# Linear attention on one core: 65-column products, masking on ScalarE and GpSimd, state products moved ahead

### What is the reference?

```python
H, HD, FD, EPS = 16, 64, 64, 1e-12
def feature_map(t, K):
    f = einsum('hdf,bhld->bhlf', K, t)
    feats = concatenate([softmax(f, -1), softmax(-f, -1)], -1)
    return maximum(feats, EPS)
q, k, v = heads(x @ Wq), heads(x @ Wk), heads(x @ Wv)
qf, kf = feature_map(q, Kq), feature_map(k, Kk)
kv = cumsum(kf[:, :, :, None, :] * v[..., None], axis=2)
o = einsum('bhlf,bhldf->bhld', qf, kv)
z = einsum('bhlf,bhlf->bhl', qf, cumsum(kf, axis=2)) + EPS
y = (o / z[..., None]) -> [b, l, H * HD]
x = x + y @ Wo
```

### What was edited?

The three sets of products that take values or state as their moving operand read 65 columns (`DV`) of it and not 128. Scores are copied out of `psD` by ScalarE, and GpSimd then sets what lies above the diagonal to zero in place with `affine_select`; the tile `upper` is gone. The products for the state come ahead of scores times values, on TensorE and on VectorE. The two buffers of `psD` are waited for by two semaphores, one for each engine that empties them. GpSimd's two scalings of a tile are placed separately in its order.

```diff
@@ -1022,14 +1022,10 @@
 
                 @block.gpsimd
                 def _(pool):
-                    sc, adds = Tally(), Tally()
-                    nc.gpsimd.memset(atT[:, 0, :], 1.0).then_inc(ones_set, 1)
+                    sc, adds, masks = Tally(), Tally(), Tally()
                     nc.gpsimd.memset(v1[:], 1.0).then_inc(l_setup, 1)
                     nc.gpsimd.memset(state[:], 0.0).then_inc(l_setup, 1)
-                    pool.wait_ge(ones_set, 1)
-                    nc.gpsimd.affine_select(out=upper[:], in_=atT[:, 0, :], compare_op=ALU.is_ge, fill=0.0, base=0,
-                                            pattern=[[1, P]], channel_multiplier=-1).then_inc(l_setup, 1)
-                    pool.wait_ge(l_setup, 3)
+                    pool.wait_ge(l_setup, 2)
...
-                    def scale(t):
-
-                        for s in range(2):
-                            f = feat[:, t % 2, s].rearrange("p h g f -> p (h g) f")
-                            pool.wait_ge(summed, sc.step())
-                            nc.gpsimd.tensor_tensor(f, f, den[:, t % 2, s].unsqueeze(2).broadcast_to([P, 2 * H1, FD]), ALU.mult
-                                                    ).then_inc(scaled, 1)
+                    def scale(t, s):
+
+                        f = feat[:, t % 2, s].rearrange("p h g f -> p (h g) f")
+                        pool.wait_ge(summed, sc.step())
+                        nc.gpsimd.tensor_tensor(f, f, den[:, t % 2, s].unsqueeze(2).broadcast_to([P, 2 * H1, FD]), ALU.mult
+                                                ).then_inc(scaled, 1)
+
+                    def mask(n):
+
+                        pool.wait_ge(a_by_act, masks.step())
+                        half = atT[:, n * HH:(n + 1) * HH, :]
+                        nc.gpsimd.affine_select(out=half, in_=half, compare_op=ALU.is_ge, fill=0.0, base=0,
+                                                pattern=[[0, HH], [1, P]], channel_multiplier=-1).then_inc(masked, 1)
 
                             combine(0, t)
-                        scale(0)
+                        scale(0, 0)
+                        scale(0, 1)
                         combine(0, AHEAD + 1)
-                        scale(1)
+                        scale(1, 0)
 
                     def batch(b, last):
                         for t in range(NT):
+                            mask(0)
+                            mask(1)
+                            if not last or t + AHEAD - 1 < NT:
+                                scale(t + AHEAD - 1, 1)
                             if not last or t + AHEAD + 2 < NT:
                                 combine(b, t + AHEAD + 2)
                             if not last or t + AHEAD < NT:
-                                scale(t + AHEAD)
+                                scale(t + AHEAD, 0)
...
                 @block.tensor
                 def _(pe):
                     A_, T_, W_, f_, r_ = Tally(), Tally(), Tally(), Tally(), Tally()
-
-                    def a_take():
-                        pe.wait_ge(a_free, A_.step())
+                    by_dve, by_act, ats = Tally(), Tally(), Tally()
+                    before_last, states = [None, None], [0]
+
+                    def a_take(act_empties=False):
+
+                        if before_last[0] is not None:
+                            free, count = before_last[0]
+                            pe.wait_ge(free, count)
+                        before_last[0] = before_last[1]
+                        if act_empties:
+                            before_last[1] = (a_by_act, by_act.step())
+                        else:
+                            before_last[1] = (a_by_dve, by_dve.step())
+                        A_.step()
                         return psD[:, (A_.pos - 1) % 2, :]
                     def a_give(ins):
@@ -1083,7 +1101,7 @@
 
                     def a_all(but=0):
 
-                        pe.wait_ge(a_free, A_.now() + 2 - but)
+                        pe.wait_ge(a_by_dve, by_dve.now() - but)
...
-                    pe.wait_ge(l_setup, 3)
-
-                    def wide(heads, hh):
-
-
-                        return heads.rearrange("p h c -> p (h c)")[:, hh * DV:hh * DV + P]
+                    pe.wait_ge(l_setup, 2)
...
                             for n in range(2):
-                                ps = a_take()
+                                ps = a_take(True)
                                 t_all(0 if n else T_HALF)
...
@@ -1177,30 +1190,32 @@
                                 project(t + AHEAD, 0)
                             for n in range(2):
                                 ps = a_take()
-                                if n == 0:
-                                    a_all(1 + more)
                                 for hh in range(n * HH, (n + 1) * HH):
                                     c = (hh - n * HH) * P
-                                    last = nc.tensor.matmul(ps[:, c:c + P], atT[:, hh, :], wide(v1[:, k], hh),
+                                    last = nc.tensor.matmul(ps[:, c:c + DV], feat[:, k, 1, hh].rearrange("p g f -> p (g f)"),
+                                                            v1[:, k, hh, :], start=True, stop=True)
+                                a_give(last)
+                            state_next = by_dve.now()
+                            for n in range(2):
+                                ps = a_take()
+                                pe.wait_ge(masked, ats.step())
+                                if n == 0:
+                                    pe.wait_ge(a_by_dve, states[0])
+                                for hh in range(n * HH, (n + 1) * HH):
+                                    c = (hh - n * HH) * P
+                                    last = nc.tensor.matmul(ps[:, c:c + DV], atT[:, hh, :], v1[:, k, hh, :],
                                                             start=True, stop=t == 0)
                                     if t > 0:
-                                        last = nc.tensor.matmul(ps[:, c:c + P], qfT[:, hh, :], wide(state[:, k], hh),
+                                        last = nc.tensor.matmul(ps[:, c:c + DV], qfT[:, hh, :], state[:, k, hh, :],
                                                                 start=False, stop=True)
                                 a_give(last)
                             if turns:
                                 turn(t + AHEAD + 1)
-
-                            for n in range(2):
-                                ps = a_take()
-                                for hh in range(n * HH, (n + 1) * HH):
-                                    c = (hh - n * HH) * P
-                                    last = nc.tensor.matmul(ps[:, c:c + P], feat[:, k, 1, hh].rearrange("p g f -> p (g f)"),
-                                                            wide(v1[:, k], hh), start=True, stop=True)
-                                a_give(last)
+                            states[0] = state_next
                             if more:
                                 project(t + AHEAD, 1)
                                 values(t + AHEAD)
-                            a_all(2 + more)
+                            a_all(more)
...
                                     nc.scalar.copy(to[:, h0:h0 + 4, :], ps.rearrange("p (h t) -> p h t", t=P)).then_inc(t_free, 1)
+                            for n in range(2):
+                                act.wait_ge(a_full, A_.step())
+                                nc.scalar.copy(atT[:, n * HH:(n + 1) * HH, :],
+                                               psD[:, (A_.pos - 1) % 2, :].rearrange("p (h t) -> p h t", t=P)).then_inc(a_by_act, 1)
+                            A_.step(4 + 2 * more)
                             if turns:
...
 
                     def a_done(ins):
-                        ins.then_inc(a_free, 1)
-
-                    dve.sem_inc(a_free, 2)
...
@@ -1364,17 +1385,21 @@
                             more, turns = not end or t + AHEAD < NT, not end or t + AHEAD + 1 < NT
                             if turns:
                                 rows_of(b, t + AHEAD + 1)
-                            for n in range(2):
-                                ps = a_get()
-                                a_done(nc.vector.tensor_tensor(atT[:, n * HH:(n + 1) * HH, :], ps.rearrange("p (h t) -> p h t", t=P),
-                                                               upper[:].unsqueeze(1).broadcast_to([P, HH, P]), ALU.mult))
+                            A_.step(2)
                             if more:
                                 shift(t + AHEAD, 0)
                             if turns:
                                 normal(b, t + AHEAD + 1)
+                            if not end or t + AHEAD - 1 < NT:
+                                sums(t + AHEAD - 1, 1)
                             for n in range(2):
-                                if n == 0 and (not end or t + AHEAD - 1 < NT):
```

(33 more changed lines are left out.)

### What did one profiled run look like?

How to read it: one execution, slowest core, us unless ns; L and a number is a source line. 1 busy time by engine, 2 the same in 40 slices (tenths; PEclk the granted TensorE clock), 3 DMA queues, 4 the chain that set the end, 5 groups by cost and what they waited for, 6 DMA issues and landing times. The chain is left out here.

```text
span 2185.0 us, 28216 instructions
## 1 busy us (share of the span) xinstructions
PE 1682.9 (77%) x11077; PEld 1104.2 (51%) x11077; DVE 1489.1 (68%) x2323; ACT 829.4 (38%) x1410; POOL 533.3 (24%) x378
## 2 busy tenths in 40 slices
PE   2688877787787872753388988889889898899777
PEld 1233333333233321543177777777777777778522
DVE  3677678777867736321778888888888888887232
ACT  0154544445354560100244434444334444343222
POOL 4001100110010110474223333333333233332000
PEclk9799998999999995755699999999999999999877
DMA  2515202110310001454000000000000000000000
GB/s 84 126 40 161 44 15 77 29 22 15 82 41 19 1 1 33 106 121 99 5 5 11 11 11 10 6 11 11 11 11 6 11 11 11 6 1 1 4 19 19
DMA packets 91728, 71.41 MB, mean 33 GB/s; under 512 B 26545, under 2 KB 84274, under 8 KB 89298
## 3 DMA queue, kind: packets, MB, share of 16 engines
q1 hardware_dynamic: 85458, 64.43, 11.2%
q0 software_dynamic: 6144, 5.25, 1.6%
HBM read 45.17 MB, written 24.30 MB: 32 GB/s over the span
## 5 line engine op out<-in xcount | busy, mean ns | idle before, releaser
L527 ACT ACTIVATE probs<-psS 128x512 f32<-128x512 f32 (+3 forms) x768 | 346.2, 492 | 356.1 <-PE psS L442 351.4
L567 DVE TENSOR_REDUCE row_max<-psD 128x1 f32<-128x128 f32 (+7 forms) x512 | 367.6, 753 | 129.0 <-PE psD L362 123.4
L1054 POOL TENSOR_TENSOR feat<-feat,den 128x2048 f32<-128x2048 f32 x64 | 231.8, 3622 | 645.1 <-DVE den L1340 645.1
L361 PE MATMUL psD<-k_stack,q_stack 127*128 127x512 bf16 (+3 forms) x768 | 226.2, 352 | 95.3 <-DVE row_max L567 66.3
L333 POOL TENSOR_SCALAR_AFFINE_SELECT probs<-probs 128x512 f32<-128x512 f32 x128 | 85.1, 665 | 707.7 <-ACT probs L527 707.7
L442 PE MATMUL psS<-q_stack,k_stack 128*128 128x512 bf16 (+3 forms) x768 | 244.3, 344 | 13.5 <-ACT probs L527 10.8
L1184 PE MATMUL psD<-v,atT 128*128 128x128 f32 x1024 | 193.9, 281 | 49.6 <-DVEq L1332 46.8
L1184 PEld LDWEIGHTS psD<-v,atT 128*128 128x128 f32 x1024 | 154.6, 194 | 70.3 <-DVEq L1332 52.5
L1235 ACT ACTIVATE feat<-feat 128x2048 f32<-128x2048 f32 x64 | 122.4, 1913 | 147.2 <-DVEq L1333 146.9
L1187 PE MATMUL psD<-state,qfT 128*128 128x128 f32 x896 | 173.2, 275 | 0.0
L457 PE MATMUL psO<-probs,v_aug 128*32 128x512 f32 (+3 forms) x1536 | 170.7, 517 | 1.0 <-POOL probs L333 0.9
(11 more groups left out here) (193 smaller groups left out, 2771.1 us busy)
## 6 DMA issues: line engine op xcount, KB each, us to landing
q_stack<-q_parts SPq DMA_DIRECT2D x48, 192.0 KB
k_stack<-k_parts SPq DMA_DIRECT2D x48, 192.0 KB
y_sums<-xe SPq DMA_DIRECT2D x16, 512.0 KB, 5.9
rows<-y_sums SPq DMA_DIRECT2D x128, 64.0 KB, 1.9
q_parts<-parts SPq DMA_DIRECT2D x4, 768.0 KB, 3.7
k_parts<-parts SPq DMA_DIRECT2D x4, 768.0 KB, 3.5
x_rows<-xe SPq DMA_DIRECT2D x4, 768.0 KB, 4.0
wg<-in_L_ffn_w_gate SPq DMA_DIRECT2D x16, 192.0 KB, 2.6
```

Of the source, the lines that this page charges most:

```text
L361: nc.tensor.matmul(ps[:, k0:k1], q, k_stack[0:P - 1, hd, k0:k1], start=True, stop=k1 < w)
L527: nc.scalar.activation(probs[:, n % (LAG + 1), j, 0:w], psS[:, (S_.pos - 1) % 3, 0:w], ACT.Exp, scale=SCALE).then_inc(exp_done, 1)
L567: d_done(nc.vector.reduce_max(row_max[:, i:i + 1], ps[:, 0:(qt + 1) * P], AX))
L1054: nc.gpsimd.tensor_tensor(f, f, den[:, t % 2, s].unsqueeze(2).broadcast_to([P, 2 * H1, FD]), ALU.mult).then_inc(scaled, 1)
```

### How long did it take before?

| | |
|---|---|
| time, median of 3 | 2182.42 us (2181.95 to 2195.81) |
| profiled execution | 2186.7 us, span 2185.0 us |
| TensorE matmul (PE) busy, whole span | 1682.9 us, 77% |
| VectorE (DVE) busy, whole span | 1489.1 us, 68% |
| ScalarE (ACT) busy, whole span | 829.4 us, 38% |
| GpSimd (POOL) busy, whole span | 533.3 us, 24% |
| of 300 us of linear attention (1400 to 1700) | PE 266.78, PEld 226.02, DVE 250.88, ACT 127.63, POOL 107.59 us; granted clock 0.99 |

### What was expected?

It took linear attention's path through VectorE's shift and sums to bound each tile: 16.5 + 8.1 + 0.7 + 3.6 + 0.3 = 29.2 to 29.3 us, gaining 26 us, plus 7 less some 4 at first tiles: 2154 us, range 2138 to 2176.

### Did it help?

The kernel now needs 14.0% more time.

The changed kernel takes 2489.44 us (2485.95 to 2495.81, 4 runs) against 2182.18 us before (4 runs, the three of the table ahead among them): a ratio of 1.140, with a 95% interval of 1.135 to 1.144. It was forecast at 2154 us, with 2176 us as the upper end.

The account below looks back on a forecast made before the run.

Parts of the forecast that it names:

- The short products: In linear attention, 65-column records issue at about 0.055 us at full clock, saving TensorE some 5.3 us of work a tile.
- The chain: Path through one linear-attention tile after the change: 29.2 to 29.3 us, a gain of 0.8 us a tile.
- that one term: Scores times values in a linear-attention tile, after the state addition frees the buffer: twice 1.8 us, 3.6 us in all.
- from the second projection to the next tile's first shift: Linear attention, from project 1 (1421.15) to the next shift (1437.68): 16.53 us of work that stays.
- shift to sums: In a linear-attention tile, VectorE shifts, normalizes and sums until 1415.71, 8.1 us after the first shift reduction at 1407.59.
- state addition: The first state addition in a linear-attention tile, 0.68 us, now frees the buffer for scores times values.
- hand-overs: Hand-overs and the turn, on the way to project 1 in a linear-attention tile: 0.3 us.
- the rival named in the prediction: Weight loads or queue make 65-column records 0.08 us: tile 30.9 us, kernel 2200 us; slower by over 1%: 0.10.
- lost overlap: Under VectorE's 8.1 us, short state products replace 3.6 us of scores times values, and TensorE sits idle.
- The forecast gave the mask no part in the sum: Two 1.2 us masking operations leave VectorE; ScalarE and GpSimd, idle over half a tile, have the mask ready long before use.

### Why was the prediction wrong?

The main cause of the 307 us is that TensorE's granted clock is 0.50 (1.2 GHz) for about half of every tile of linear attention, which cost 237 us; the rest, 70 us, is what the new order costs at full clock. The clock falls because the change cuts the products to 65 columns, which take as long as 128, and lets TensorE wait between them. The kernel took 2489.44 us after the change and 2182.18 before. The share of the clock is shown by one changed kernel: with repeated products in both of TensorE's waits, 46 records more in each tile, the changed kernel took 2252.05 us in place of 2489.44, at a clock of 1.00.

Point by point:

- **The short products were to save half their time; they save nothing.** The prediction took 0.055 us for a record of 65 columns at full clock, from the 64-column records of the stage's setup at half clock, 0.105 us apart. In the changed kernel they are 0.11 us apart, as with 128 columns (16 records take 1.90 and 1.95 us). The setup's records load weights of 64 rows, in the upper and the lower half of the rows by turns, and such pairs overlap. In a run that gave the state's products weights of this kind, records on one half were 0.11 us apart, by turns on both halves 0.05 to 0.06, and with weights of 64 columns 0.066. The columns of weights set the pace, and the change left them at 128. This agrees with the Trainium skill, "TensorE: Matmul & The Clock Gate", section "LDWEIGHTS (loading the stationary operand)", by which a load takes its columns divided by 1.2 in ns whatever its rows, an estimate of 107 ns for 128 and 53 ns for 64. At full clock that is near what was measured (0.11 and 0.066 us); at half clock the records of scores times values are 0.214 us apart, twice the rule, and the measurement decides. The same page, in "The mechanism" of its part on small matmuls, has loads overlap running matmuls only on different groups of rows. The records by turns on two halves agree. But a 128-column record on all rows streams for an estimated 0.107 us (a quarter of the 0.43 us between the 512-column records of a projection), and such records come every 0.11 us, loads included: there loads overlap matmuls on the same rows too.
- **The chain (the path that sets a tile's time) was right at full clock, with that one term mis-sized.** It was: from the second projection to the next tile's first shift 16.5 us, shift to sums 8.1, state addition 0.7, scores times values 3.6, hand-overs 0.3, together 29.2 to 29.3 us a tile. Scores times values are 64 records, at 0.107 us 6.9 us in place of 3.6. With that the sum is 32.5 to 32.6 us, and the tile with both waits filled, at full clock, measured 32.46, where the tile before takes 30.09. Before the change what stood between the sums and the second projection was 5.4 us (1415.71 to 1421.15: the state products, 3.84 us, and waits); with the new order it is the 7.9 us of the last three terms, which is why the order costs time. (The prediction also says that 3.6 us of scores times values ran under VectorE's shift and sums before; it was both halves, from 1407.39 to 1416.1 with a wait of 1.32 us. Its sum doesn't use the figure.) The right reading of that one row alone would have given some 2260 us (2.4 us in each of 32 tiles), slower by some 3.5%, and the rival named in the prediction (weight loads set the pace, 0.08 us a record, 2200 us) had the mechanism at too small a size.
- **The clock was not in the sum at all.** It was 0.99 before and was taken as given. The prediction saw that the new order lets TensorE sit idle under the shift and priced it as lost overlap only. This is the step that cost most. After the change the clock falls in the stretch right after the 3.2 us wait and comes back some 20 us later, so that scores times values take 13.71 us where they would take 6.9. The projection behind them takes 3.62 us instead of 1.88.
- **Columns and idle time act together on the clock.** With 65 columns alone, order and mask as before, the kernel took 2360.98 us (1.080 of 2186.86 in that comparison); TensorE's wait for the shift is then as before (48.3 us in 32 tiles against 46.8, 1.5 us a tile on the mean), but the clock is 0.79. With the new order alone, at 128 columns, it took 2282.27 us (1.045 of 2183.23) at 0.95. With both the clock is 0.75 and the ratio 1.140, about what the two multiply to (1.080 x 1.045 = 1.129, which the intervals don't tell from it). 65 columns with both waits filled kept a clock of 1.00, and 128 columns with both waits open had 0.95: only the two together brought it to 0.75. What the columns change most is how long the clock stays down: half clock lasted less than 4 us in a tile of the new order with 128 columns, and some 20 us with 65, through all 13.7 us of scores times values and into the 512-column projection behind it. The Trainium skill's page "TensorE: Matmul & The Clock Gate", section "HAM oscillation — how this bites in real kernels", ascribes such a falling clock to waits between bursts of matmuls. The trace agrees that the fall comes after a wait, and both waits filled took it away; but here a wait of 1.5 us on the mean that 128-column products stood nearly without harm (0.99) was enough between 65-column ones.
- **The mask's move is neutral.** With 128 columns put back, the changed kernel took 2272.59 us (1.040), the new order alone with the mask on VectorE 1.045. At 65 columns in the old order it is 1.080 with either mask. That VectorE is spared 2.4 us a tile buys nothing, since it waits for the projection just after: its wait there grew from 0.49 us to between 5.7 and 6.1 us. The forecast gave the mask no part in the sum, and in this it was right.

That the 65-column products, with waits between them, bring the clock down is shown by the two runs that change the columns alone (the kernel before with 65 columns, the changed kernel with 128) and by the one that fills the waits. How the chip arrives at the granted clock is open, and no run here looks inside that.

### What carries over to other kernels?

Before cutting the moving columns of a matmul, look at what spaces its records: if the loading of the weights does, fewer columns save nothing and can cost the clock. Take a price per record only from records with weights of the same columns and in the same place of the array. And when a change lets TensorE wait longer or gives it shorter products, put the granted clock into the forecast: look in the trace of before for the stretches where it already falls, and try the change with the gap filled.

### What did the runs show of the hardware that was not expected?

- More work made the kernel faster: 46 records more a tile, 2489.44 to 2252.05 us; and columns whose results nobody reads made it faster too, 2489.44 to 2272.59 us.
- TensorE's busy share in the profile doesn't foretell the clock: 92% busy at a clock of 0.77 (65 columns, order and mask of before), 88% at 0.99 (128 columns). Part of the 92% is the half clock itself, at which the same records last longer.
- At half clock, 13 us of 65-column products without a pause didn't bring the clock back (0.50 throughout); 128-column products in the same place were back at 1.00 within 4 us.
- The kernel before already had the effect, at the first tile of a sequence, where the products with the state are missing. Busy time by stretch of the kernel before:

```profile
1340.00:1348.00 8.00, 8.00 (x62) 6.89 (x61) 4.30 (x6) 6.83 (x9) 3.49 (x1) 1.00 0.01 2
1348.00:1356.00 8.00, 2.75 (x23) 2.32 (x22) 7.54 (x12) 1.91 (x1) 1.18 (x1) 1.00 0.00 0
1356.00:1360.00 4.00, 4.00 (x25) 4.00 (x25) 3.97 (x5) 0.00 (x0) 4.00 (x2) 0.64 0.00 0
```

TensorE is busy for 2.75 of 8 us, and the clock of the next 4 us is 0.64. Whoever had looked at single tiles rather than at the mean of 0.99 could have seen the risk ahead of the change.
